# One unrolled attention program that holds the token normalisation, V for two pairs at once, low weight parts by GpSimd

## What was changed

Setup and attention become one program of plain Python loops: all 32 pairs are written out. Only the first two groups of 512 tokens are normalised ahead of the attention; group n + 2 is turned in pair n, for the first six pairs. The copies hT and hcur and their transfers are gone: V is computed from hT_hi and hT_lo for two pairs together, in three fp32r matmuls of 256 columns per token tile in place of one fp32 matmul of 128 columns per tile and pair. x stays in a tile of its own (x2), so it is not loaded again. The low parts Wlo (and WVlo) are subtracted by GpSimd instead of VectorE. In the last chunk TensorE sums four tiles of exponentials itself, and VectorE does the last normalisation.

```
-            setup_stage(nc, g)
             attention_stage(nc, g)
...
-        V = sb("V", [P, 2, 8, P])
+        V = sb("V", [P, 2, 8, 2, P])
...
         UNITS = {(0, 0): ("k", 1, 0), (0, 1): ("k", 1, 1), (1, 1): ("q", 1, 0), (2, 1): ("rs", 0, 1),
-                 (3, 1): ("fc", -1, 0), (4, 1): ("v", 1, 0), (5, 0): ("v", 1, 1), (5, 1): ("q", 1, 1),
+                 (3, 1): ("fc", -1, 0), (4, 1): ("v", 0, 0), (5, 0): ("v", 0, 1), (5, 1): ("q", 1, 1),
                  (6, 1): ("rs", 1, 0), (7, 1): ("fc", -1, 1)}
-        LAST_ON_POOL = 6
+        LAST_ON_POOL = 5
...
+            if where == H_AT and n + 2 < GROUPS:
+                return "h", n + 2, 0
...
+            def low(n):
+                pool.wait_ge(s_hi, n + 1)
+                cols = group_cols(n)
+                G.tensor_tensor(g.hT_lo[:, cols], hx[:, n % 2, :], g.hT_hi[:, cols].bitcast(F32), ALU.subtract).then_inc(s_lo, 1)
+
+            def split_w(m):
+                pool.wait_ge(w_hi, m + 1)
+                for h in range(2):
+                    last = G.tensor_tensor(Wlo[:, :, h, :], Wraw[:, m % 2, h, :, :], Whi[:, :, h, :].bitcast(F32), ALU.subtract)
+                last.then_inc(w_lo, 1)
...
+                        if t == 4 and ch == 0 and n + 2 < GROUPS:
+                            low(n + 2)
+                        if t == 5 and ch == 0 and n % 2 == 0 and has(n + 2):
+                            split_wv(n + 2)
+                        if t == 4 and ch == 1 and has(n + 2):
+                            split_w(n + 2)
...
+            split_w(0)
+            act.wait_ge(s_modT, 1)
+            hidden(0, ps_s[:, 0, 0, :])
+            hidden(1, ps_s[:, 0, 1, :])
+            unit("k", 0, 0, ps_w)
+            unit("q", 0, 0, ps_o)
...
                 elif kind == "v":
-                    pe.wait_ge(hcur_in, 16 * (m + 1))
-                    pe.wait_ge(wraw_in[u], 16 * (m // 2 + 1))
-                    for i in range(4):
-                        t = 4 * ch + i
-                        last = T.matmul(ps_w[:, i * P:(i + 1) * P], hcur[:, t * P:(t + 1) * P], Wraw[:, u, :, 2, :],
-                                        start=True, stop=True)
+                    pe.wait_ge(wv_lo, m // 2 + 1)
+                    pe.wait_ge(s_lo, m // PAIRS * 2 + 2)
+                    wh, wl = (w[:, :, :, :].rearrange("p a h d -> p (a h d)") for w in (WVhi, WVlo))
+                    for i in range(2):
+                        at_ = m // PAIRS * L + (2 * ch + i) * P
+                        hi, lo = g.hT_hi[:, at_:at_ + P], g.hT_lo[:, at_:at_ + P]
+                        out = ps_w[:, 256 * i:256 * i + 256]
+                        T.matmul(out, hi, wh, start=True, stop=False)
+                        T.matmul(out, hi, wl, start=False, stop=False)
+                        last = T.matmul(out, lo, wh, start=False, stop=True)
                     last.then_inc(v_proj, 1)
...
+                elif kind == "h":
+                    pe.wait_ge(s_xn, m + 1)
+                    for i in range(4):
+                        last = T.transpose(ps_w[:, i * P:(i + 1) * P], xn[:, m % 2, i, :], g.ident[:, :])
+                    last.then_inc(s_xt, 1)
...
-        f.x2 = g.hT[:, :].rearrange("p (t e) -> p t e", e=P)
+        f.x2 = g.x2
```

More of the change, by code:

```diff
@@ L371, in attention_stage @@
         pick = sb("pick", [P, 2, 32])
+        xn = sb("xn", [P, 2, 4, P])
+        hx = sb("hx", [P, 2, 512])
+        st = sb("st", [P, TILES, 6])
+        mv = sb("mv", [P, TILES, 2])
+        sd = sb("sd", [P, TILES])
+        rs = sb("rs", [P, TILES])
+        rows = sb("rows", [64, P])
+        on_row = sb("on_row", [1, 2 * P])
+        silu = sb("silu", [P, 4, B])
+        tmpT = sb("tmpT", [P, 4, B])
+        silu_rep = flat(PR[:, 5, :, :])[:, 0:B * P].rearrange("p (b q) -> p b q", b=B)
+        wfc = flat(PR[:, 6, :, :]).rearrange("p (k q) -> p k q", k=8)
+        wm = flat(PR[:, 7, :, :])[:, 0:6 * P]
         ps_s = psum("ps_s", [P, 2, 2, 512])
@@ L488, in spread @@
                                  rs_dram[ch, :, h, :].partition_broadcast(64)).then_inc(r_in[ch], 16)
-            def first():
-                load_w(0, 0)
-                load_h(0)
-                load_w(1, 1)
-                load_fc(0, 0)
-                load_h(1)
-            def pair(n, u):
+            load_x(0)
+            bv = b_qkv.rearrange("(p h t d) -> t p h d", h=2, t=3, d=64)
+            for col, t in ((C_BQ, 0), (C_BK, 1), (C_BV, 2)):
+                sp.dma_start(rows[col:col + 8, 64:128], bv[t, :, 1, :]).then_inc(s_rows, 16)
+            sp.dma_start(wm, wmod).then_inc(s_wm, 16)
+            load_w(0)
+            load_x(1)
+            load_wv(0)
+            load_x(2)
+            load_x(3)
+            sp.dma_start(wfc, wfc_v).then_inc(s_wfc, 16)
+            load_w(1)
+            load_fc(0)
+            for n in range(NP):
+                if n == 0:
+                    load_wv(2)
                 if has(n + 2):
-                    load_w(n + 2, u)
+                    load_w(n + 2)
+                if n % 2 and has(n + 3):
+                    load_wv(n + 3)
                 if has(n - 1):
                     spread(n - 1, 1)
-                if has(n + 2):
-                    load_h(n + 2)
                 spread(n, 0)
                 if has(n + 1):
-                    load_fc(n + 1, 1 - u)
-            def last():
-                spread(NP - 1, 1)
-                sp.wait_ge(hcur_in, 16 * NP)
-                xv = g.X.rearrange("b l e -> (b l) e").rearrange("(t p) e -> p t e", p=P)
-                for b in range(B):
-                    sp.dma_start(g.hT[:, b * L:(b + 1) * L].rearrange("p (t e) -> p t e", e=P), xv[:, 8 * b:8 * b + 8, :]).then_inc(g.x_in, 16)
-            run(sp, pair, first, last)
+                    load_fc(n + 1)
+            spread(NP - 1, 1)
         @block.gpsimd
@@ L539, in pair @@
+            G.affine_select(out=mask[64:128, :, :], in_=mask[64:128, :, :], compare_op=ALU.is_equal, fill=0.0,
+                            base=0, pattern=[[-1, 4], [0, P]], channel_multiplier=1).then_inc(s_mask, 1)
+            pool.wait_ge(s_mask, 3)
+            G.memset(g.attnT[:, :], 0.0).then_inc(s_init, 1)
+            split_w(0)
+            low(0)
+            low(1)
+            split_wv(0)
+            split_w(1)
+            for n in range(NP):
                 for ch in range(2):
@@ L541, in pair @@
                     wait(pool, sums_mm, chunk - 1)
-                    for t in range(1, LAST_ON_POOL if isinstance(n, int) and chunk == 2 * NP - 1 else 8):
+                    for t in range(1, LAST_ON_POOL if chunk == 2 * NP - 1 else 8):
                         pool.wait_ge(exp_done, 16 * n + 8 * ch + t + 1)
@@ L598, in copy_o @@
                 A.activation(Oraw[:, ch, :], ps_o, ACT.Copy).then_inc(o_copied, 1)
-            def unit_here(n, u, where):
-                x = unit_at(n, where)
-                if x:
-                    unit(x[0], x[1], unit_u(where, u), x[2], ps_w)
-            def pair(n, u):
+            act.dma_start(rows[C_C:C_C + 4, :], c).then_inc(s_rows, 16)
+            bv = b_qkv.rearrange("(p h t d) -> t p h d", h=2, t=3, d=64)
+            for col, t in ((C_BQ, 0), (C_BK, 1), (C_BV, 2)):
+                act.dma_start(rows[col:col + 8, 0:64], bv[t, :, 0, :]).then_inc(s_rows, 16)
@@ new lines, in _ @@
+            A.activation(sd[:, 8:TILES], mv[:, 8:TILES, 1], ACT.Sqrt, bias=g.eps[:, 0:1]).then_inc(s_sd, 1)
+            unit("v", 0, 0, ps_o)
+            unit("v", 0, 1, ps_w)
+            unit("v", 0, 2, ps_o)
+            unit("v", 0, 3, ps_w)
+            unit("q", 0, 1, ps_o)
+            split_w(1)
+            act.wait_ge(s_modrep, 1)
+            A.activation(g.mod_rep[:, 0, :, :], ps_s[:, 1, 1, :], ACT.Copy).then_inc(s_repcopied, 1)
+            act.wait_ge(s_bv, 1)
+            for n in range(NP):
@@ L619, in pair @@
                         copy_o(n, 0)
-                    unit_here(n, u, (j, 1))
+                    if unit_at(n, (j, 1)):
+                        unit(*unit_at(n, (j, 1)), ps_w)
+                    if j == 1 and n % 2 == 0 and has(n + 2):
+                        split_wv(n + 2)
                     if j == 5 and has(n + 2):
-                        split_w(n + 2, u)
-            def last():
-                copy_o(NP - 1, 1)
-            run(act, pair, first, last)
+                        split_w(n + 2)
         @block.vector
@@ L631, in _, with link, token_stats, aggregate @@
             D = nc.vector
-            def split_w(m, u):
-                dve.wait_ge(w_hi, m + 1)
-                for h in range(2):
-                    last = D.tensor_tensor(Wlo[:, :, h, :], Wraw[:, u, h, 0:2, :], Whi[:, :, h, :].bitcast(F32), ALU.subtract)
-                last.then_inc(w_lo, 1)
-            def reduce_max(m, ch, i, kc, count, banks=ps_mx):
+            done = [0]
+            def link(ins):
+                done[0] += 1
+                ins.then_inc(s_v, 1)
+                dve.wait_ge(s_v, done[0])
```

(212 more changed lines are left out.)

508 lines of the change are left out of this document (200 added, 308 removed).

## What the kernel has to compute

```
x [4, 1024, 128]; 16 heads of 64; all float32
h = layernorm(x) * (1 + ca) + sa            # sa, ca, ... = silu(c) @ wmod, one vector per batch
Q, K, V = split(h @ W_qkv + b_qkv)          # per head
attn = softmax(Q K^T / 8)                   # 1024 x 1024 per head, 64 heads in all
x = x + ga * ((attn V) @ W_fc + b_fc)
h = layernorm(x) * (1 + cb) + sb
x = x + gb * ffn(h)                         # router, 4 experts, top 2, layernorm
```

## The kernel as it stood

| what | value |
|---|---|
| profiled execution, its span | 1731.22 us, 1729.5 us |
| TensorE, VectorE, ScalarE, GpSimd busy | 94%, 64%, 48%, 70% |
| 0 to 80 us, TensorE busy | 43.61 us, granted clock 0.65 to 1.00 |
| 400 to 800 us: TensorE, GpSimd, VectorE, ScalarE busy | 399.16, 320.58, 249.05, 190.43 us |
| 1500 to 1550 us, TensorE busy | 25.16 us |
| V, TensorE line 772 | 504 passes seen, mean 288 ns |
| additions of exponentials, GpSimd line 547 | 382 seen, mean 2390 ns |
| maxima, VectorE line 644 | 508 seen, mean 1218 ns |

### Its profile

The page is one execution under the profiler, slowest core; times in us unless marked ns, Lnnn a source line. Parts: engine busy times, 40 slices in busy tenths (PEclk is TensorE's granted clock), DMA queues, the critical chain, the costliest instruction groups (busy, mean ns, idle before and its releaser), DMA issues. The chain is left out here.

```text
span 1729.5 us, 31100 instructions
## 1 busy us (share of the span) xinstructions
PE 1626.4 (94%) x10443; PEld 930.6 (54%) x10443; DVE 1109.9 (64%) x1919; ACT 828.5 (48%) x1176; POOL 1214.4 (70%) x584
## 2 busy tenths in 40 slices
PE   3799999999999999999999999999999999757996
PEld 3454555555555555555555555555555555345886
DVE  5567666666666666666666666666666665296887
ACT  3344444444444444444444444444444444236874
POOL 3287778887887787778777888887777778520134
PEclk8799999999999999999999999999999999867999
DMA  2000000000000000000000000000000000300101
GB/s 87 24 25 31 31 32 31 31 31 29 25 25 31 30 31 31 31 31 31 31 18 31 31 31 31 31 27 28 30 31 31 31 26 15 92 0 25 43 26 31
DMA packets 66882, 54.15 MB, mean 31 GB/s; under 512 B 4733, under 2 KB 61082, under 8 KB 66842
## 3 DMA queue, kind: packets, MB, share of 16 engines
q1 hardware_dynamic: 66688, 53.63, 9.6%
q10 hardware_dynamic: 154, 0.03, 0.0%
HBM read 31.35 MB, written 2.36 MB: 19 GB/s over the span
## 5 line engine op out<-in xcount | busy, mean ns | idle before, releaser
L547 POOL TENSOR_TENSOR ACC<-ACC,PR 128x1024 f32<-128x1024 f32 x382 | 913.1, 2390 | 203.0 <-ACT PR L614 183.6
L644 DVE TENSOR_REDUCE NMH<-ps_mx 128x2 f32<-128x1024 f32 x508 | 618.7, 1218 | 503.8 <-PE ps_mx L816 503.8
L614 ACT ACTIVATE PR<-ps_s 128x1024 f32<-128x1024 f32 x512 | 497.8, 1023 | 522.2 <-PE ps_s L837 519.6
L847 PE MATMUL ps_o<-PR,V 128*64 128x512 f32 x2048 | 497.7, 607 | 0.0
L847 PEld LDWEIGHTS ps_o<-PR,V 128*64 128x64 f32 x2048 | 124.5, 136 | 231.7 <-issue 156.5
L816 PE MATMUL ps_mx<-KH,QH 64*128 64x512 f32 x1016 | 230.4, 448 | 7.2 <-DVE NMH L644 7.2
L547 POOL TENSOR_TENSOR ACC<-PR 128x1024 f32<-128x1024 f32 x64 | 151.3, 2364 | 107.0 <-ACT PR L614 106.9
L831 PE MATMUL ps_s<-QH,KH 64*128 64x512 f32 x1024 | 204.6, 394 | 0.0
L833 PE MATMUL ps_s<-QL,KH 64*128 64x512 f32 x1024 | 203.8, 392 | 0.0
L835 PE MATMUL ps_s<-QH,KL 64*128 64x512 f32 x1024 | 203.4, 391 | 0.0
L837 PE MATMUL ps_s<-NR,onesr 64*128 64x512 f32 x1024 | 202.4, 389 | 0.0
(11 more groups left out here) (208 smaller groups left out, 1754.5 us busy)
## 6 DMA issues: line engine op xcount, KB each, us to landing
hcur<-hT SPq DMA_DIRECT2D x32, 512.0 KB, 3.0
R<-rs_dram SPq DMA_DIRECT2D x128, 128.0 KB, 3.0
Wraw<-in_L_attn_W_qkv SPq DMA_DIRECT2D x32, 192.0 KB, 2.4
x<-in_L_attn_X SPq DMA_DIRECT2D x4, 512.0 KB, 5.2
Wfc<-in_L_attn_W_fc SPq DMA_DIRECT2D x32, 64.0 KB, 2.3
hT<-in_L_attn_X SPq DMA_DIRECT2D x4, 512.0 KB, 5.9
out<-e_res SPq DMA_DIRECT2D x7, 256.0 KB, 2.3
e_hTs<-hT_hi SPq DMA_DIRECT2D x6, 256.0 KB, 2.3
```

The lines of the kernel that those rows point to most:

```text
L547: G.tensor_tensor(ACC[:, ch, :, :], a, PR[:, t, :, :], ALU.add).then_inc(added, 1)
L614: A.activation(PR[:, t, :, :], ps_s[:, s % 2, :, :], ACT.Exp, scale=SCALE).then_inc(exp_done, 1)
L644: D.tensor_reduce(NMH[:, ch, kc, :, i], banks[:, :, :], AX, ALU.max, negate=True).then_inc(mx_red, 1)
L847: last = T.matmul(ps_o[half(h), :], V[:, u, t, half(h)], PR[:, t, h, :], start=(t == 0), stop=(t == 7))
```

## Expected

TensorE was taken as the bound from about 80 to 1500 us, so there only columns taken from it count. The terms -16 + 4.5 - 19 - 6 = -36.5 us gave 1696 us, range 1680 to 1713.

## Timing with the edit

Run time went down by 1.8%.

The changed kernel takes 1699.82 us (median of 4 runs, 1699.17 to 1703.47) against 1732.16 us before (1731.09 to 1732.89): ratio 0.9818, 95% interval 0.9801 to 0.9835. It is 32.3 us faster; 1696 us was predicted, with a range of 1680 to 1713. The two profiled spans are 1729.5 and 1698.1 us, 31.4 us apart, and the traces split this at five marks that both kernels pass: the first and the last scores pass, in the router stage its start and the start of its second set of transposes, and the start of the experts.

What follows compares the result with a forecast made beforehand.

Steps and rivals of the forecast that it cites:

- The start: Before the first scores: first projection near 21 us instead of 43.35, -22 us, less 3 us squeezed in; net -19 us.
- V: V units in the pairs: six fp32r matmuls, about 0.8 us against 1.08; 60 units save some 0.27 us each, 16 us.
- Transposes moved into the pairs: Six groups of transposes move into TensorE's bound stretch, 0.65 us each and a turn of the bank: +4.5 us.
- Low parts to GpSimd: Low parts of the weights move from VectorE to GpSimd, 80% busy; both have slack, so worth nothing.
- The unrolled program: Counter-case: 32 unrolled pairs make TensorE wait for code, 1.5 us each, and V gains vanish: 1760 us; given little chance.
- The end: After the pairs: load of x at 1501.04 gone, last sums without VectorE's two additions; -6 us.
- the side that had been given 0.01: Whole kernel: the outcome "same", given 0.01, beside faster 0.95 and slower 0.04.

Runs made afterwards that it cites:

- the router edit: Changed kernel, but in the router stage GpSimd subtracts the low part of only 8 of 512 columns a group, the rest zero: 1699.92 us.

## Review

### Why the prediction was right in its direction and size, and which steps missed

The main cause of the 32.3 us is that the attention starts earlier. The first scores pass moved from 67.17 to 46.47 us, -20.7 us, and with all eight groups normalised ahead of the first projection again, and nothing else undone, it went back to 61.83 us: 15.4 of the 20.7 us are the six groups that now pass beside the attention (11.5 us net, as they lengthen the pairs). The other 5.3 us, with the barrier, the weight loads behind it and the order of the small work in them, were not taken apart. The second cause is the stretch of 32 pairs, -15.1 us. By the distances between transposes of the maxima, the V units gave some 12 us of it, the end of the hardware loop 4, and a late maximum that is gone 4; the transposes that moved in took 3.5, and the rest, a loss of some 2 us, lies mostly in the first pair. A loss of 6.5 us in the router stage took some of both back.

- **The start, forecast at -19 us.** The argument was that modT is ready at 18 us while the first projection starts at 43.35, with two groups of work needed between; the first projection was forecast near 21 us with 3 us lost again before the scores. It came at 20.12 us, and 2.5 us were lost. The mechanism held, and the first projection came within 0.1 us of this in every build that starts with two groups. The size had luck in it: in an execution of a build whose code is the same up to the router, TensorE stayed slow for longer behind the first projection and the first scores came at 53.58 us, so that the start would have given 13.6 us.
- **V, forecast at 0.27 us a unit and 16 us in all.** The mechanism, fewer and cheaper passes on the engine that is the bound, was right, the size was not: the unit went from 1.08 to 0.90 us, 0.18 us, 60 units 11 us. Some 2 us more came from a place that the sum did not count: the last pair but one has no V unit any more (its half went from 22.43 to 20.28 us), since V is made for two pairs ahead and four units stand before the first pair instead of two. The six matmuls do start 0.12 us apart but for the second (0.23 us), and the unit ends 0.2 us behind the last start; these turns, 0.2 us in all, were left out. The reason given, 256 columns being half of 512, was wrong as well: with each matmul cut into two of 128 columns they still started 0.11 us apart, the unit took 1.49 us and the kernel 1745.1 us. The load of 128x128 weights for each is the likely floor, argued and not shown, and the columns of the second pair pass for nothing. By the Trainium skill, "TensorE: Matmul & The Clock Gate", section "LDWEIGHTS (loading the stationary operand)", a load takes about P / 1.2 ns for P columns, which makes an estimate of 107 ns for 128. The 0.11 us between starts here agree, though the profile's record of one such load lasts 0.19 us. In fp32 two pairs at once gave next to nothing (1.06 us against 1.08).
- **Transposes moved into the pairs, forecast at +4.5 us.** One group costs 0.59 us, six 3.5; with all groups ahead of the first projection the pairs took 3.9 us less. Held.
- **Low parts to GpSimd, forecast at nothing.** This step failed. "Both have slack" was read from averages: a steady pair is indeed 44.19 us with either engine, but with all low parts of the weights subtracted by VectorE the kernel took 1707.2 us, 7.4 more, and its 32 pairs 12.9 more. In three half-pairs VectorE also makes gate vectors and rows; its operations end there only behind GpSimd's additions (a 128x512 product took 2.88 us, and 1.60 us where Wlo wasn't ahead of it), the maximum comes late, TensorE waits 1.8 to 3.0 us, and its mean granted clock in those half-pairs is 0.87 to 0.94 instead of 1.00. Each costs 4 us. What the move gave against the kernel before is one such event, at 150 us: its two half-pairs there take 49.0 us instead of 44.7. At the same place the changed kernel's take 44.8 instead of 44.2, and the 0.6 us are the transposes of a group. The other two events come with the low part of V's weights, which only the changed kernel needs, so there the move spares a loss that V in fp32r would have brought. By the Trainium skill, "SBUF — State Buffer", section "SBUF: two separate sides", VectorE and GpSimd share a port pair as an exclusive lock: a GpSimd instruction and a VectorE one that runs in a two-port mode (or has two inputs in SBUF, where the GpSimd one reads SBUF) do not use it together, and the one that comes second is blocked until the first is done. The rows agree: an operation of VectorE on one element lasted until 1499.80 us, GpSimd's subtraction beside it until 1499.79, and the gate products of 2.88 and 1.60 us both ended 0.55 us behind an addition of GpSimd.
- **The unrolled program.** The strongest counter-case was that 32 pairs written out make TensorE wait for code, 1.5 us a pair, +48 us; no row gave that price, and the loop has 14 rounds of two pairs, not 16. It fell the other way: the half of a pair without V took 22.25 us in the loop, and 22.09 us both in the pair written out behind the loop and in the changed kernel. These 0.15 us in each of 28 pairs are some 4 us, for which the sum had no term.
- **The end, forecast at -6 us.** It gave 1.8 us from the last scores pass to the router. Summing by TensorE let the last sums begin 2.4 us nearer to the last scores pass (8.2 us behind it before, 5.8 after), but they take 1.9 us instead of 0.6, so they end 1.1 us nearer; VectorE's last normalisation gave another 0.6 us (0.69 us against GpSimd's 1.26). The load of x, issued at 1501.04, was not on the path: the last addition to attnT, at 1507.01, had waited for TensorE's output projection, and the router began 1.04 us behind it, as it does (1.05 us) in the changed kernel, which has no such load. That a transfer starts late is no proof that someone waits for it.
- **Missing from the sum: the router, +6.5 us.** Its code did not change, and no term stood for it. VectorE's normalisation (1.1 us for four tiles) takes 2.2 us when GpSimd's 1.3 us subtraction falls on it, and which groups are hit differs from build to build: 26.65 us in the trace before, 33.10 in the changed one, 26.65 to 32.94 in four other builds with that router, and 24.0 and 23.6 us in the two kernels with nearly all of the subtraction left out. TensorE is slow in part of it too (eight matmuls of a group took 1.97 instead of 1.07 us in every second group of the changed kernel), and the two shares of the 6.5 us were not told apart.

The errors cancel in part: start 1.7 us better than forecast, pairs 3.6 better (11.5 forecast net of the transposes), end 4.2 worse, router 6.5 worse. -36.5 was forecast, the spans gave -31.4. That the total came near is partly this cancelling. The chances were too sharp: the forecast lies 2.1% below the kernel before and the measured time 1.8%, so with a change counted from 2% on it came out on the side that had been given 0.01.

### What to carry to other kernels

Ask of a serial head what the first work of the bounding engine truly needs; two of eight groups were enough here, and the 15.4 us that this gave at the start are as much as the 15.1 us gained in all 32 pairs. Judge a move of small operations between engines at the crowded moments, not by the busy share: one late maximum cost TensorE 2 to 3 us of waiting and the pair 4. If each fp32r matmul brings its own 128x128 weights, 256 columns cost the same as 128 (0.11 to 0.12 us between starts), so batch at least that far; in fp32 the same batching gave next to nothing.

### What the runs showed of the hardware that had not been expected

The same instructions can leave TensorE's slower speed at different times, and the granted clock in the record need not show it. In the changed kernel and in its build with the router edit, whose code up to the router is the same, TensorE's starts agree within 0.02 us up to 31.7 us; then the V matmuls of the one go 0.12 us apart and those of the other stay at 0.21, though the granted clock of the stretch is given as 1.00 for both. The windows of the changed kernel, then of the other (window, its length, TensorE's busy time and in brackets its instructions, granted clock, DMA):

```profile
34.00:37.00 3.00, 3.00 (x18) 1.00 0.00 0
```

```profile
34.00:37.00 3.00, 3.00 (x13) 1.00 0.00 0
```

18 matmul records in 3 us against 13; the first scores pass came at 53.58 us instead of 46.47, and the 32 pairs took another 2.6 us more, nearly all in the first. So the head of this kernel carries 7 to 10 us of luck from one execution to another. What tips it was not tried. The build with V pair by pair lost 9 us in the same place, of which its longer V units are a part.

A second surprise: VectorE's smallest operations are not small beside a busy GpSimd. One element took 1.01 us in the router, and in the build with the subtractions on VectorE the 128x4 product behind the gate vectors took 2.21 us.
